# Expert layers in 32 unpadded tiles and 39 masked steps, with streamed first weights

### Which function is being tuned?

```python
gates = xf @ gate_w.T + gate_b                       # xf: 2048 x 128
weights, indices = jax.lax.top_k(gates, 2)
weights = jax.nn.softmax(weights, axis=-1)
for e in range(8):
    w_e = jnp.sum(weights * (indices == e), axis=-1, keepdims=True)
    h = jax.nn.gelu(xf @ w1[e] + b1[e], approximate=False)   # w1[e]: 128 x 512
    out = out + w_e * (h @ w2[e] + b2[e])                    # w2[e]: 512 x 128
```

### What was edited?

Rows are no longer padded: the sorted rows fill 32 tiles. A tile that holds rows of several experts is worked on once for each of them, which makes at most 39 steps. Each step computes the whole tile with one expert's weights, and a mask per row adds only that expert's rows into the tile's output, which starts at zero. Turned tiles and outputs live in rings of 16. A scatter of tile t waits for step t+7. The first weights are loaded by the sync queue from memory for each step, at an address in a register; the second weights are read by TensorE at an address in a register, without a copy; VectorE copies the biases alone (132 columns).

```diff
-NT = 2 * T + E - 1
-NTP = 40
+NT = 2 * T
+NS = NT + E - 1
+RING = 16
+WCUR = CH + HK + P
...
+            for v, to in ((steps, tile_f), (base, from_f), (ends, to_f)):
+                link(nc.vector.tensor_tensor(of_at, is_at, by_expert(v), ALU.mult))
+                link(nc.vector.tensor_reduce(to, of_at, AX_X, ALU.add))
...
+            nc.vector.tensor_tensor(mask, mask, to_f, ALU.mult).then_inc(S["expert_ready"], 1)
...
             def fetch(j):
...
-                nc.vector.tensor_copy(wcur[:, j % 3, :], experts[:, bass.ds(e, 1), :].squeeze(1)).then_inc(S["w_ready"], 1)
+                nc.vector.tensor_copy(wcur[:, j % 3, CH:], experts[:, bass.ds(e, 1), CH:WCUR].squeeze(1)).then_inc(S["w_ready"], 1)
...
+            def tile_in(t):
+                nc.vector.wait_ge(*S("x_turned", t + 1))
+                if t >= RING:
+                    nc.vector.wait_ge(*S("h_done", t - RING + E))
+                    nc.vector.wait_ge(*S(f"put{t % 4}", 16 * ((t - RING) // 4 + 1)))
+                nc.vector.memset(yo[:, t % RING, :], 0.0)
+                nc.vector.tensor_copy(xgT[:, t % RING, :], bank[4 + t % 2][:, 0:P]).then_inc(S["xt_tile"], 1)
+
+            def step_out(j):
+                r = nc.vector.value_load(ring_of[0:1, j:j + 1].bitcast(I32), min_val=0, max_val=RING - 1)
                 nc.vector.wait_ge(*S("y_done", j + 1))
...
+                to = yo[:, bass.ds(r, 1), :].squeeze(1)
+                link(nc.vector.tensor_tensor(y_plus[:, j % 2, :], bank[2 + j % 2][:, 0:P], wcur[:, j % 3, CH + HK:], ALU.add))
+                nc.vector.wait_ge(*S("xt_tile", min(j, NT - 1) + 1))
+                if j:
+                    nc.vector.wait_ge(*S("y_ready", j))
+                nc.vector.scalar_tensor_tensor(out=to, in0=y_plus[:, j % 2, :], scalar=mask[:, j:j + 1], in1=to,
+                                               op0=ALU.mult, op1=ALU.add).then_inc(S["y_ready"], 1)
...
+            def scatter(t):
+                nc.gpsimd.wait_ge(*S("y_ready", t + E))
...
+            for j in range(NS):
                 if j + 4 < NT:
                     gather(j + 4)
-                scatter(j)
+                if j >= E - 1:
+                    scatter(j - E + 1)
...
             def g1(j):
                 nc.tensor.wait_ge(*S("w_ready", j + 1))
-                nc.tensor.wait_ge(*S("xt_tile", j + 1))
+                nc.tensor.wait_ge(*S(f"w1_in{j % 3}", 16 * (j // 3 + 1)))
+                nc.tensor.wait_ge(*S("xt_tile", min(j, NT - 1) + 1))
...
+                r = nc.tensor.value_load(ring_of[0:1, j:j + 1].bitcast(I32), min_val=0, max_val=RING - 1)
...
-                                           xgT[:, j % 2, :], start=True, stop=True)
+                                           xgT[:, bass.ds(r, 1), :].squeeze(1), start=True, stop=True)
...
             def g2(j):
...
+                e = nc.tensor.value_load(expert_of[0:1, j:j + 1].bitcast(I32), min_val=0, max_val=E - 1)
...
-                                           wcur[:, j % 3, CH + m * P:CH + (m + 1) * P], start=(m == 0), stop=(m == HK - 1))
+                                           experts[:, bass.ds(e, 1), WCUR + m * P:WCUR + (m + 1) * P].squeeze(1),
+                                           start=(m == 0), stop=(m == HK - 1))
...
+        def moe_stream(S):
+            w1 = A["L0_ffn_w1"]
+            nc.sync.wait_ge(*S("expert_ready", 1))
+            for j in range(NS):
+                e = nc.sync.value_load(expert_of[0:1, j:j + 1].bitcast(I32), min_val=0, max_val=E - 1)
+                if j >= 3:
+                    nc.sync.wait_ge(*S("h_done", j - 2))
+                nc.sync.dma_start(wcur[:, j % 3, 0:CH], w1[bass.ds(e, 1)].squeeze(0)).then_inc(S[f"w1_in{j % 3}"], 16)
```

More of the change, by code:

```diff
@@ L22 @@
 HK = 4
-NT = 2 * T + E - 1
-NTP = 40
+NT = 2 * T
+NS = NT + E - 1
+NSP = 40
+RING = 16
 WROW = 2 * CH + HK + P
+WCUR = CH + HK + P
 F32 = mybir.dt.float32
@@ L132, in program @@
         experts = flat_units(0, E * WROW).rearrange("p (e r) -> p e r", e=E)
-        wcur = flat_units(19 * CH, 3 * WROW).rearrange("p (q r) -> p q r", q=3)
+        wcur = flat_units(19 * CH, 3 * WCUR).rearrange("p (q r) -> p q r", q=3)
         hf = flat_units(26 * CH, 2 * CH).rearrange("p (q n) -> p q n", q=2)
-        xg, xgT, yo = (flat_units((28 + z) * CH, CH).rearrange("p (q d) -> p q d", d=P) for z in range(3))
+        xg = flat_units(28 * CH, CH).rearrange("p (q d) -> p q d", d=P)
+        y_plus = flat_units(29 * CH, 2 * P).rearrange("p (q d) -> p q d", d=P)
+        xgT = flat_units(31 * CH, RING * P).rearrange("p (q d) -> p q d", d=P)
+        yo = flat_units(35 * CH, RING * P).rearrange("p (q d) -> p q d", d=P)
         xT_gate = arena[:, 31:35, :]
         hot_s = flat_units(31 * CH, 4 * CH).bitcast(BF16).rearrange("p (n q) -> p n q", q=P)
-        hot_j = flat_units(35 * CH, T * 2 * NTP).bitcast(BF16).rearrange("p (n z j) -> p n z j", z=2, j=NTP)
-        in_j = flat_units(38 * CH, T * NTP).bitcast(BF16).rearrange("p (n j) -> p n j", j=NTP)
+        hot_j = flat_units(35 * CH, T * 2 * NT).bitcast(BF16).rearrange("p (n z j) -> p n z j", z=2, j=NT)
+        in_j = flat_units(38 * CH, T * NT).bitcast(BF16).rearrange("p (n j) -> p n j", j=NT)
         y_back = flat_units(31 * CH, 8 * CH).rearrange("p (k t d) -> p k t d", k=2, t=T)
@@ L142, in program @@
         inc8 = flat_units(18 * CH + 32 + 2 * T * E, T * E).rearrange("p (e t) -> p e t", e=E)
-        cmp8 = flat_units(18 * CH + 32, NTP * E).rearrange("p (j e) -> p j e", e=E)
+        begun, ended, is_at, of_at = (flat_units(23 * CH + z * NSP * E, NSP * E).rearrange("p (j e) -> p j e", e=E)
+                                      for z in range(4))
+        step_small = flat_units(23 * CH + 4 * NSP * E, 6 * NSP).rearrange("p (z j) -> p z j", z=6)
+        tile_f, from_f, to_f, pos_f, mask, expert_f = (step_small[:, z] for z in range(6))
+        token_np = flat_units(39 * CH, 2 * NT)
         at8 = flat_units(39 * CH + 128, T * E).rearrange("p (e t) -> p e t", e=E)
         tiny = flat_units(39 * CH + 256, 256)
-        n_tiles, n_tiles_f, tiles_to, tiles_from, n_of = (tiny[:, 8 * z:8 * z + 8] for z in range(5))
+        ends, base, whole, steps, steps_to = (tiny[:, 8 * z:8 * z + 8] for z in range(5))
         slot_f, slot_i, slot_j, slot_s = (tiny[:, 40 + 32 * z:72 + 32 * z] for z in range(4))
-        rows_i, expert_of = (tiny[:, 168 + 40 * z:208 + 40 * z] for z in range(2))
-        rows_in = flat_units(39 * CH, NTP)
+        rows_i = tiny[:, 168:200]
+        step_ints = flat_units(18 * CH + 32, 2 * NSP)
+        expert_of, ring_of = (step_ints[:, z * NSP:(z + 1) * NSP] for z in range(2))
         picks = gsm[:, 0:2]
@@ L153, in program @@
         xrows = [nc.dram_tensor(f"expert_rows{k}", (2 * T * P, P), F32, kind="Internal").ap() for k in range(2)]
-        yrows = [nc.dram_tensor(f"expert_outs{k}", (2 * T * P + NTP * P, P), F32, kind="Internal").ap() for k in range(2)]
+        yrows = [nc.dram_tensor(f"expert_outs{k}", (2 * T * P, P), F32, kind="Internal").ap() for k in range(2)]
         def by_token(rows):
@@ L185, in uses @@
         def uses(q):
-            return len(range(q, NT, 4))
+            return NT // 4
         class Stage:
@@ L200, in program @@
             xh_ready=T, xt_turned=C, xt_ready=C, gates_done=1, logits_ready=1, exp_ready=1, picked=1, ranked=1,
-            hot_ready=3, hot_done=1, rows_ready=1, expert_ready=1, w_loaded=16 * 3 * E, w_bias=1, w_ready=NT,
-            x_turned=NT, xt_tile=NT, h_done=NT, hf_ready=HK * NT, y_done=NT, y_ready=NT, rows_stored=16 * 2 * C,
+            hot_ready=3, hot_done=1, rows_ready=1, expert_ready=2, w_loaded=16 * 2 * E, w_bias=1, w_ready=NS,
+            x_turned=NT, xt_tile=NT, h_done=NS, hf_ready=HK * NS, y_done=NS, y_ready=NS, rows_stored=16 * 2 * C,
             **{f"got{q}": 16 * uses(q) for q in range(4)}, **{f"put{q}": 16 * uses(q) for q in range(4)},
-            **{f"back{c}": 16 for c in range(C)})
+            **{f"w1_in{q}": 16 * NS // 3 for q in range(3)}, **{f"back{c}": 16 for c in range(C)})
         moe_sems = {name: sem(f"{name}_moe") for name in MOE_COUNTS}
@@ L333, in moe_dve @@
             nc.vector.wait_ge(*S("ranked", 1))
-            nc.vector.wait_ge(s_route, 8)
+            nc.vector.wait_ge(s_route, 7)
             link(nc.vector.tensor_tensor_scan(inc8.rearrange(flat8), later[:].rearrange(flat8), total, 0.0, ALU.mult,
                                               ALU.add))
[L337 to L341, removed]
+            n_of = inc8[:, :, T - 1]
+            link(nc.vector.tensor_tensor_scan(ends, ones[:].to_broadcast([P, E]), n_of, 0.0, ALU.mult, ALU.add))
+            link(nc.vector.tensor_tensor(base, ends, n_of, ALU.subtract))
             link(nc.vector.tensor_tensor(at8.rearrange(flat8), inc8.rearrange(flat8), total, ALU.subtract))
             link(nc.vector.tensor_tensor(at8.rearrange(flat8), at8.rearrange(flat8), within, ALU.add))
```

(93 more changed lines are left out.)

36 lines of the change are left out of this document (4 added, 32 removed).

### What did one profiled run look like?

How to read it: one execution, slowest core, us unless ns; L and a number is a source line. 1 busy time by engine, 2 the same in 40 slices (tenths; PEclk the granted TensorE clock), 3 DMA queues, 4 the chain that set the end, 5 groups by cost and what they waited for, 6 DMA issues and landing times.

```text
span 900.9 us, 11056 instructions
## 1 busy us (share of the span) xinstructions
PE 619.1 (69%) x3404; PEld 492.3 (55%) x3404; DVE 558.6 (62%) x1435; ACT 348.5 (39%) x957; POOL 365.3 (41%) x442
## 2 busy tenths in 40 slices
PE   4187776068792677770499996257777768389997
PEld 4176775045572666670377884134444444267787
DVE  5655443848877444446699134988877783499612
ACT  1044443043531344441365523255444534156640
POOL 3167776441560677764500003544444431350000
PEclk9999999559685899995699996658888778679999
DMA  7821111200034111114102000000000000100301
GB/s 206 251 71 48 48 47 45 91 1 0 27 122 156 39 49 46 51 43 146 47 1 75 20 1 0 0 1 0 0 1 1 0 0 1 47 1 1 94 1 47
DMA packets 41104, 41.12 MB, mean 46 GB/s; under 512 B 5108, under 2 KB 30230, under 8 KB 41046
## 3 DMA queue, kind: packets, MB, share of 16 engines
q1 hardware_dynamic: 36054, 30.19, 10.8%
q0 software_dynamic: 4992, 10.23, 3.6%
HBM read 30.05 MB, written 10.35 MB: 45 GB/s over the span
## 4 chain that ended last, share of the span: by engine, by line
PE 33%; DVE 29%; POOL 18%; issue 8%; DMA 6%; ACT 5%; DVEq 0%; SPq 0%; ACTq 0%; POOLq 0%
POOL arena L477 7%; POOL expert_outs L481 7%; DMA arena<-expert_rows,arena 4%; DVE nmax L955 4%; PE bank L1154 3%; PE bank L1125 3%; PE bank L1140 3%; PE bank L494 2%; PE bank L1598 2%; PE bank L1105 2%; DVE XH L282 2%; PE bank L1599 2%; PE bank L1583 2%; PE bank L496 2%; PE bank L495 2%
## 5 line engine op out<-in xcount | busy, mean ns | idle before, releaser
L462 ACT ACTIVATE arena<-bank,arena 128x128 f32<-128x128 f32 x312 | 89.2, 368 | 162.3 <-PE bank L552 162.3
L477 POOL DMA_INDIRECT arena<-expert_rows,arena x78 | 85.3, 1094 | 75.5 <-DVE arena L384 52.4
L396 DVE COPY arena<-arena 128x1156 f32 x78 | 61.4, 787 | 63.4 <-DVE arena L408 52.8
L481 POOL DMA_INDIRECT expert_outs<-arena x78 | 84.2, 1080 | 34.7 <-issue 21.3
L552 PE MATMUL bank<-arena 128*128 128x128 f32 x624 | 86.7, 284 | 1.4 <-DVE arena L396 0.9
L561 PE MATMUL bank<-arena 128*128 128x128 f32 x624 | 82.1, 275 | 0.0
L552 PEld LDWEIGHTS bank<-arena 128*128 128x128 f32 x624 | 78.9, 198 | 2.3 <-DVE arena L396 2.3
L561 PEld LDWEIGHTS bank<-arena 128*128 128x128 f32 x624 | 76.0, 192 | 0.0
L256 POOL TENSOR_SCALAR rs<-mv 128x4 f32<-128x4 f32 x28 | 6.6, 237 | 166.9 <-DVE mv L240 166.9
L544 PE MATMUL bank<-ident,arena 128*128 128x128 f32 x78 | 26.1, 335 | 56.7 <-DMA arena<-expert_rows,arena 55.1
L1019 ACT ACTIVATE arena<-bank,nmax 128x512 f32<-128x512 f32 x64 | 43.5, 690 | 31.5 <-DVE nmax L955 31.5
(11 more groups left out here) (289 smaller groups left out, 1579.7 us busy)
## 6 DMA issues: line engine op xcount, KB each, us to landing
arena<-in_L_ffn_w_dram SPq DMA_DIRECT2D x56, 256.0 KB, 4.5
expert_rows<-XH SPq DMA_DIRECT2D x16, 256.0 KB, 5.2
arena<-expert_outs SPq DMA_DIRECT2D x8, 512.0 KB, 6.5
arena<-expert_rows,arena POOLq DMA_INDIRECT x78, 2.7
expert_outs<-arena POOLq DMA_INDIRECT x78, 2.3
X<-in_L_attn_x_dram SPq DMA_DIRECT2D x4, 256.0 KB, 3.3
arena<-in_L_ffn_b_dram SPq DMA_DIRECT2D x16, 64.0 KB, 5.1
wraw<-in_L_ffn_w_dram SPq DMA_DIRECT2D x4, 256.0 KB, 7.3
```

The lines of the kernel that those rows point to most:

```text
L396: nc.vector.tensor_copy(wcur[:, j % 3, :], experts[:, bass.ds(e, 1), :].squeeze(1)).then_inc(S["w_ready"], 1)
L462: nc.scalar.activation(hf[:, j % 2, m * P:(m + 1) * P], bank[j % 2][:, m * P:(m + 1) * P], ACT.Gelu, bias=wcur[:, j % 3, 2 * CH + m:2 * CH ...
L477: nc.gpsimd.indirect_dma_start(xg[:, j % 4, :], None, xrows[k], rows_of(j, rows_in)).then_inc(S[f"got{j % 4}"], 16)
L481: nc.gpsimd.indirect_dma_start(yrows[k], rows_of(j, rows_i), yo[:, j % 4, :], None).then_inc(S[f"put{j % 4}"], 16)
```

### What were the times without the change?

| what | value |
|---|---|
| time, median of 3 | 902.76 us (901.53 to 903.14) |
| profiled execution, its own time | 902.63 us |
| profiled execution, span | 900.9 us |
| first gather starts, last scatter ends, first expert stage | 40.24 us, 154.58 us |
| the same, second expert stage | 293.52 us, 406.60 us |
| busy over the span: TensorE, VectorE, GpSimd | 69%, 62%, 41% |
| GpSimd in the chain that ended last | 18% of the span |

### What was predicted before the run?

GpSimd's 2.81 us round set the pace before; longer steps would make 117 us per stage, some 8 us more, plus 1 to 2 us of routing. Twice 9 or 10 us gives 922 us, range 885 to 970.

### Did it help?

Run time went up by 0.75%.

The changed kernel takes 907.33 us (median of 6) beside 902.37 us of the kernel before in the same runs; the ratio is 1.0075 with a 95% interval of 1.0039 to 1.0112. It is slower, by 5 us between the medians and by 0.75% in the ratio. Its profiled execution took 905.85 us, with a span of 904.1 us.

A forecast was written before the change was run, and what follows sets the result against it.

The forecast's parts named there:

- GpSimd's saving: Expert stages: 64 instead of 78 issues save about 20 us per stage, appearing only in the first 7 and last 11 steps.
- register loads would cost: Each step: one VectorE load, seen as 0.83 us idle, becomes two; TensorE gets two; about a third of each expected to show.
- The step that failed: Step length in expert stages: 0.33 + 2.1 + 0.5 = 3.0 us where tiles turn, 2.7 us where they don't.
- the longer way to the scatter: Loop through scatter, gather and 2.7 us landing in the expert stages: grows by the longer output too.
- the long step of 3.1 us: Expert stages: 28 steps of 3.1 us and 11 of 2.7 us make 117 us per stage.
- The 8: Steps of each expert stage: 117 us, some 8 us more than 39 times 2.81 us.
- The direction: Whole kernel: slower with chance 0.67, within 0.2% 0.05, faster by over 0.2% 0.28.
- The work ahead of the first matmul: Start of each expert stage: added routing on VectorE costs a net 1 to 2 us before the first matmul.
- The weights streamed from memory: Weight loads in the expert stages: they have two steps to land and should not be waited for.
- The other side: Register loads hide behind running matmuls: 21 steps at 2.7, 18 at 2.5, 102 us per stage, kernel 888 us; faster 0.28.

### Why was the prediction right in direction and wrong in size?

**The main cause.** With fewer gathers and scatters GpSimd needed 44.3 us less, but this can only shorten the first and the last steps of a stage, where gathers or scatters stand alone. There a loop through VectorE and TensorE took over the pace, and a register load on each engine stands in that loop: about 0.84 us between VectorE's output and its next copy, and 0.81 us between that copy and TensorE's matmuls, of 4.96 us for two steps. With all register loads of the two engines left out, and their operands' addresses constant, the kernel took 881.09 us (0.9745 of the kernel before) in place of 907.33 us (1.0075); 23.0 of the 27.5 us that went from the steps went from the first nine and the last eleven of each stage. With only TensorE's load moved ahead of its waits it took 898.06 us (0.9966). That the time rose, and did not only stay, comes from smaller pieces: the two stages lost 8.1 us, 3.7 of them ahead of the first GELU, 3.4 in the steps, all in the first stage, and 1.0 after the last GELU.

**That GpSimd's saving would not show: right.** The prediction said that 14 issues fewer in a stage save some 20 us of GpSimd, and that it shows only where gathers or scatters stand alone, as 39 steps remain. GpSimd's busy time in gathers and scatters fell by 44.3 us over both stages, and its idle time ahead of scatters rose from 34.7 to 75.0 us.

**That register loads would cost: right, and they were charged by a wrong rule.** The prediction let a third of each of TensorE's two loads show. In fact the load ahead of the first group shows: TensorE stands idle there for 44.5 us over 78 steps, and with the load moved ahead of its waits for 13.5 us, so the load is worth 31 us of idle, 0.40 us a step. The load ahead of the second group shows not at all (0.1 us): it runs while the first group's matmuls do. What counts is not how many loads there are but whether a load stands behind a wait that ends late. Moving it ahead of that wait, without taking it away, gained as much, within the noise, as leaving out both of TensorE's loads (898.06 and 896.75 us, both at 0.9966).

**The step that failed: what a step is made of, and so its size.** The prediction took a step to be TensorE's own work in a row, 0.33 us for the turn, 2.1 for two groups of matmuls and 0.5 for its two loads, raised to 3.1 us by the longer way to the scatter, and 2.7 us where no tile turns, 117 us in all. VectorE's load had no term in it. The runs show the loop through both engines in its place, with TensorE idle for part of it: in the last steps of the first stage it makes 2.48 us a step, and VectorE's load stands in it with the 0.84 us that the sum left out. Two terms were too big. The matmul groups were added as 2 times 1.06 us, though they start 0.89 to 0.99 us apart and overlap, as they did before the change (366.08 and 366.98 us); alone they need 1.79 us a step. And the long step of 3.1 us was charged to 28 steps, where the first nine take 2.97 and 2.50 us and the middle 2.87 and 2.85 us. Measured between first and last GELU, 38 intervals, are 107.56 and 102.89 us, against 103.76 and 103.29 us before. So the steps cost 3.8 us more in the first stage and 0.4 us less in the second, not 8 us more in each. The 8 was itself rounded up: 117 is 7 more than 39 times 2.81, and 2.81 us was one round of GpSimd, where the mean step before was 2.72 to 2.73 us.

**The direction: right in part by luck.** Most of the forecast loss was to come from longer steps. In the second stage the steps did not get longer; that stage lost 2.2 us, by the work ahead of its first GELU and behind its last.

**The work ahead of the first matmul: right.** 1 to 2 us were forecast; from first gather to first GELU it is 1.5 and 2.1 us more. VectorE runs three masked sums of 0.49 us twice each and small operations after the rows are known, while the first gather lands.

**What the prediction had not seen.** In the first stage VectorE also does work of another block between the steps. The first nine steps take 2.97 us there beside 2.50 us in the second stage, which has none of that work (before: 2.64 and 2.51 us). The growth is 3 of the 8.1 us that the two stages lost. That GpSimd's round hid this work before, and that VectorE in the loop lays it bare now, is read from the traces and was not tried apart.

**The weights streamed from memory: right.** They were forecast to be no wait. They land 2.8 us after issue (median, 4.0 at most), and with the first weights put back into SBUF and copied by VectorE the kernel took 912.15 us (1.0120), no faster.

**The other side, as it was put: partly right.** The way to a faster kernel was said to be that loads hide wholly behind matmuls, with 888 us. They did not; but without loads 881 us came out, so the estimate of what they are worth was, if anything, low: the first nine and the last eleven steps then took 1.97 to 2.30 us, where 2.5 had been reckoned for steps in which gathers or scatters stand alone.

### What carries over to other kernels?

When work is taken off the engine that sets the pace, look for the next loop before counting the gain: here 44 us of GpSimd's work went, and a loop at nearly the same pace took over. Put a register load that needs no late result ahead of the waits in its engine's program, since behind a late wait its 0.8 us lies bare, while behind long queued work it costs nothing. And undo suspects together as well as one at a time: TensorE's loads alone were worth about 10 us, VectorE's one about 4 us, all of them together, with a second one of VectorE and the register addresses, about 26 us. In the last steps the two engines' rounds were almost equally long: 2.30 us on VectorE with TensorE's load moved, 2.25 to 2.32 us on TensorE with VectorE's left out.

### What did the runs show of the hardware that was not expected?

A copy on VectorE can be held until an indirect DMA's issue on GpSimd ends. In the last steps of the first stage the copies of 132 columns (the biases) that start at 141.61, 143.92 and 146.57 us end at 142.04, 144.36 and 147.00 us; GpSimd's issues that were then running end at 142.02, 144.33 and 146.97 us. Those copies start 0.56 us into the issue and take 0.43 us, against 0.23 us where no issue runs, as in the first line here, ahead of the stage's first scatter. Not every copy that meets an issue is held: that of the second line starts 0.42 us into the scatter of 92.02 us and takes 0.23 us too.

```profile
54.09 0.23 DVE L422 COPY arena<-arena 128x132 f32 x1 [0.84 <-DVE arena L440]
...
92.44 0.23 DVE L422 COPY arena<-arena 128x132 f32 x1 [0.85 <-DVE arena L440]
```

Before the change it went the other way too: the gather issued at 365.55 us took 1.28 us and ended 0.13 us after the copy of 365.94 us that it met. With copies of 1,156 columns GpSimd's gathers took 1,094 ns and its scatters 1,080 ns on average, with the short copies 972 and 984 ns. With copies of 644 columns, most of which start 0.54 us or more into an issue, they took 976 and 981 ns.

The Trainium skill, page "SBUF — State Buffer", section "SBUF: two separate sides", says that GpSimd and VectorE, in operations that use both of its ports, share a pair of ports under an exclusive lock, and that whichever starts first holds it for its whole instruction while the other blocks. The waits on both sides agree with a lock; the copy of 92.44 us does not agree with one that is held for the whole issue. That a lock is the reason is argued from these coincidences, not tried apart.

A register load lets the engine's queued work go on. The second matmul group starts without idle time although a load stands ahead of it (0.1 us of idle in 78 steps). The Trainium skill, page "Advanced Engine Details and Errata", section "Sequencer and Instruction Queues", says that the sequencer pushes engine instructions into a queue and executes control instructions itself, and that other engine instructions can be read and queued meanwhile. The trace agrees in that the first group's matmuls, queued ahead of the load, run on during it; it does not show that any are queued during a load. The load ahead of the first group shows the limit: a wait that ends late holds the load itself back, and 31 of the 44.5 us of idle ahead of that group went when the load was moved.
